# Experts' second layer with the activations as weights and W2 as moving rows; mixing tile reordered on PE, ACT and DVE

**Profiler page.** How to read it: one execution, slowest core, us unless ns; L and a number is a source line. 1 busy time by engine, 2 the same in 40 slices (tenths; PEclk the granted TensorE clock), 3 DMA queues, 4 the chain that set the end, 5 groups by cost and what they waited for, 6 DMA issues and landing times.

```text
span 725.6 us, 14044 instructions
## 1 busy us (share of the span) xinstructions
PE 641.3 (88%) x4512; PEld 573.7 (79%) x4512; DVE 572.1 (79%) x1245; ACT 337.5 (47%) x718; POOL 161.2 (22%) x182
## 2 busy tenths in 40 slices
PE   2699999999999999992358999999999999999993
PEld 2677777777787777771147899999999999999992
DVE  3599999999955656657976968979797979798861
ACT  2611111111134333334004757778695858596841
POOL 4500000000000000002011423526262534445341
PEclk9989999999999999995556999999999999999998
DMA  8800000000000111017005574776769594958511
GB/s 244 235 1 1 0 0 0 0 0 0 1 1 30 43 42 56 30 54 251 9 11 184 175 242 130 244 251 206 251 196 309 173 319 139 302 191 250 199 22 21
DMA packets 43934, 87.37 MB, mean 120 GB/s; under 512 B 2509, under 2 KB 2672, under 8 KB 43907
## 3 DMA queue, kind: packets, MB, share of 16 engines
q1 hardware_dynamic: 40367, 80.80, 33.6%
q0 software_dynamic: 3072, 6.13, 4.1%
q10 hardware_dynamic: 468, 0.10, 0.1%
HBM read 78.85 MB, written 8.18 MB: 120 GB/s over the span
## 4 chain that ended last, share of the span: by engine, by line
PE 62%; DVE 21%; issue 8%; ACT 2%; DVEq 1%; POOL 0%; ACTq 0%; POOLq 0%
PE bank L785 17%; PE bank L786 11%; PE bank L548 9%; PE bank L576 7%; PE bank L658 5%; DVE pre L1517 3%; DVE parts L1479 3%; DVE hid L1492 3%; PE bank L600 3%; PE bank L591 2%; DVE slot1h L1463 1%; DVE X L1288 1%; PE bank L779 1%; DVE n_over L1390 1%; DVE stats L1296 1%
## 5 line engine op out<-in xcount | busy, mean ns | idle before, releaser
L995 ACT ACTIVATE parts<-raw 128x512 fp32r<-128x512 f32 x256 | 142.4, 619 | 33.5 <-PE bank L786 30.3
L785 PE MATMUL bank<-xgT,parts 128*128 128x376 f32 x512 | 151.8, 339 | 3.2 <-DVE pre L1517 1.8
L785 PE MATMUL bank<-hid,parts 128*128 128x376 f32 x512 | 152.2, 339 | 1.3 <-DVE pre L1517 1.3
L786 PE MATMUL bank<-xgT,parts 128*128 128x256 f32 x512 | 144.1, 281 | 0.0
L786 PE MATMUL bank<-hid,parts 128*128 128x256 f32 x512 | 144.0, 281 | 0.0
L1479 DVE TENSOR_TENSOR parts<-raw,parts 128x512 fp32r<-128x512 f32 x192 | 122.8, 681 | 24.3 <-ACT parts L995 23.1
L785 PEld LDWEIGHTS bank<-xgT,parts 128*128 128x128 f32 x512 | 97.3, 190 | 4.1 <-DVE pre L1517 2.3
L785 PEld LDWEIGHTS bank<-hid,parts 128*128 128x128 f32 x512 | 96.2, 188 | 3.7 <-DVE pre L1517 3.1
L786 PEld LDWEIGHTS bank<-xgT,parts 128*128 128x128 f32 x512 | 98.9, 193 | 0.0
L786 PEld LDWEIGHTS bank<-hid,parts 128*128 128x128 f32 x512 | 96.7, 189 | 0.0
L548 PEld LDWEIGHTS bank<-key1h,src_w 128*128 128x128 bf16 x972 | 65.9, 103 | 22.7 <-DVE src_w L1128 11.5
(11 more groups left out here) (245 smaller groups left out, 915.2 us busy)
## 6 DMA issues: line engine op xcount, KB each, us to landing
raw<-in_L_ffn_w_dram SPq DMA_DIRECT2D x64, 1024.0 KB, 6.1
out_dram<-X SPq DMA_DIRECT2D x10, 250.0 KB
xn_rows<-xn_t SPq DMA_DIRECT2D x10, 250.0 KB
X<-in_x_dram SPq DMA_DIRECT2D x1, 2240.0 KB
raw_qk<-in_L_mix_W_qkv_dram SPq DMA_DIRECT2D x1, 2048.0 KB, 8.4
raw_g<-in_L_gnn_W_dram SPq DMA_DIRECT2D x1, 1024.0 KB, 17.5
Wv<-in_L_mix_W_qkv_dram SPq DMA_DIRECT2D x1, 1024.0 KB, 21.0
Wo<-in_L_mix_W_out_dram SPq DMA_DIRECT2D x1, 1024.0 KB, 21.6
```

The source lines that it names most:

```text
L785: mm(ps[:, 0:2 * SLOTS], parts[:, slot, 0, row, cols], moving, start=start, stop=False, skip_group_check=True)
L786: return mm(ps[:, 0:WIDE], parts[:, slot, 1, row, cols], moving[:, 0:WIDE], start=False, stop=stop, skip_group_check=True)
L995: av(parts[:, c % WR, 0, j, :], raw[:, c % WR, j, :], ACT.Copy).then_inc(w_hi_ready, 1)
```

**Timings so far.**

| | before |
|---|---|
| median of 3 runs (lowest, highest) | 727.71 us (727.43, 729.01) |
| the profiled execution: time, span | 727.38 us, 725.6 us |
| busy PE / DVE / ACT / POOL | 641.3 / 572.1 / 337.5 / 161.2 us |
| experts at full pace, 530 to 580 us: busy PE / DVE / ACT | 49.56 / 44.84 / 39.53 of 50 us |
| mixing, 250 to 300 us: busy PE / DVE / ACT | 47.16 / 30.98 / 19.14 of 50 us |
| granted clock of TensorE in both stretches | 1.00 |
| reduction of a first-layer result, DVE, L1517, 128 times | 541 ns each |
| low part of two GELU outputs, DVE, L1492, 64 times | 1119 ns each |
| low part of a row of weights, DVE, L1479, 192 times | 681 ns each |
| sum of y, DVE, L1500 (32 times); weighing of y, DVE, L1506 (8 times) | 353 ns; 738 ns each |

**Task.**

```python
cap = int(CF * T / NE)                      # 187 slots for each of 8 experts
sel_w, sel_idx = jax.lax.top_k(wm.T, cap)   # which nodes an expert takes, and their gate weights
xg = xf[sel_idx]                            # [8, 187, 512]
h = gelu(einsum('ecd,edh->ech', xg, w1) + b1[:, None, :])    # first layer, 512 -> 2048
out = einsum('ech,ehd->ecd', h, w2) + b2[:, None, :]         # second layer, 2048 -> 512
weighted = out * sel_w[..., None]
of = zeros((T, D)).at[sel_idx.reshape(-1)].add(weighted.reshape(-1, D))
```

**Patch.** In the second layer the GELU's outputs (128 slots high; the other 60 slots high and, beside them on the upper 64 columns, their low parts; then the low parts of the first 128) become PE's weights, and whole rows of W2 (512 columns) move. The result stands by slots, in two banks, and needs no turning. The third product of the last 60 slots comes out on partitions 64 to 127 of the second bank and is added by DVE. b2 is loaded for each expert, spread over the partitions, and added by DVE; ACT weighs. Slots are blocked 128 + 59 instead of 96 + 91. The first layer has four banks instead of three. Padding columns of `hid` are zeroed once. In the mixing tile, PE turns the normalized rows after the second half of the aggregation and gates after `attend`; ACT copies them after the two Relus, and DVE takes the logits after its last addition to X.

```diff
-    SB = 96
+    SB, HALF = P, P // 2
     BLOCKS = (slice(0, SB), slice(SB, SLOTS))
-    ROWS = 2 * SB
+    ROWS = SB + HALF
...
-        hid = em("hid", [P, HT, 2 * SLOTS], F32R)
+        hid = em("hid", [P, HT, 2 * ROWS], F32R)
...
 # PE, mix_tile
                 aggregate(t, 0)
-                turn_xn2(t - 1)
                 if not last_one:
                     spread(t + 1)
                 aggregate(t, 1)
+                turn_xn2(t - 1)
+                attend(t)
                 pe.wait_ge(xn2T_ready, t)
                 gate(t - 1)
-                attend(t)
 # PE, experts
-            PH, PX, PO = (bank[0], bank[1], bank[4]), (bank[2], bank[3]), (*bank[5:8], bank[4])
+            PH, PX, PY = (bank[0], bank[1], bank[4], bank[7]), (bank[2], bank[3]), (bank[5], bank[6])
...
-            def turn_out(e):
...
+            def slot_product(q, slot, row):
+
+                w_hi, w_lo = parts[:, slot, 0, row, :], parts[:, slot, 1, row, :]
+                first_hi, rest, first_lo = hid[:, q, 0:SB], hid[:, q, SB:2 * SB], hid[:, q, 2 * SB:]
+                begins, ends = q == 0, q == HT - 1
+                mm(PY[0][:], first_hi, w_hi, start=begins, stop=False)
+                mm(PY[0][:], first_hi, w_lo, start=False, stop=False)
+                mm(PY[0][:], first_lo, w_hi, start=False, stop=ends)
+                mm(PY[1][:], rest, w_hi, start=begins, stop=False)
+                return mm(PY[1][:], rest, w_lo, start=False, stop=ends)
...
-                        pe.wait_ge(y_ready, e * 2 + 2)
...
-                            if q == 2 and not first:
-                                pe.wait_ge(yT_ready, e)
                             for k in range(KD):
-                                last = split_product(PH[q % 3], c % WR, k, j, xgT[:, k, :], k == 0, k == KD - 1)
+                                last = split_product(PH[q % 4], c % WR, k, j, xgT[:, k, :], k == 0, k == KD - 1)
...
-                            for d in range(KD):
-                                if q == 0 and d == KD - 1:
-                                    pe.wait_ge(pre_ready, e * HT + (HT + 2))
-                                last = split_product(PO[d], c % WR, j, d, hid[:, q, :], q == 0, q == HT - 1)
+                            if q == 0 and not first:
+                                pe.wait_ge(y_summed, e * 2)
+                            last = slot_product(q, c % WR, j)
...
-                    if c == 0 and not first:
-                        turn_out(e - 1)
 # ACT, mix_tile: take_xn2(t - 1) moves behind agg_neg and agg_pos. ACT, experts
-            def cross_y(e):
...
+            def load_b2(e):
+                act.dma_start(b2_all[:], b2[ds(e, 1), :].rearrange("e d -> (e d)").partition_broadcast(P)).then_inc(b2_in, 16)
+
+            def weigh_y(e):
+                for c, n in enumerate((SB, HALF)):
+                    act.wait_ge(y_summed, e * 2 + (c + 1))
+                    av(y[0:n, c, :], y[0:n, c, :], ACT.Copy, scale=slot_w[0:n, ds(e, 1), c]).then_inc(y_ready, 1)
...
                     if c == 1 and not first:
-                        take_y(e - 1)
+                        weigh_y(e - 1)
+                        load_b2(e)
 # DVE, mix_tile: logits(t - 1) moves behind the third addition to X. DVE, experts
-                v.tensor_tensor(hid[:, q:q + 2, SLOTS:], gel[:, q % 4:q % 4 + 2, :], hid[:, q:q + 2, 0:SLOTS].bitcast(F32),
+                two = slice(q % 4, q % 4 + 2)
+                v.tensor_tensor(hid[:, q:q + 2, 2 * SB:], gel[:, two, 0:SB], hid[:, q:q + 2, 0:SB].bitcast(F32), ALU.subtract)
+                v.tensor_tensor(hid[:, q:q + 2, ROWS:ROWS + SLOTS - SB], gel[:, two, SB:], hid[:, q:q + 2, SB:SLOTS].bitcast(F32),
                                 ALU.subtract).then_inc(hid_lo_ready, 1)
-            def add_y(e):
...
+            def sum_y(e, n):
+
+                if n == 0:
+                    dve.wait_ge(piece_out, e * NCH + 2 * NCH)
+                    dve.wait_ge(b2_in, e * 16 + 16)
+                    dve.wait_ge(y_free, e + 1)
+                    v.tensor_tensor(y[:, 0, :], PY[0][:], b2_all[:], ALU.add).then_inc(y_summed, 1)
+                elif n == 1:
+                    v.tensor_tensor(y_low[:], PY[1][HALF:P, :], b2_all[HALF:P, :], ALU.add).then_inc(y_low_ready, 1)
+                else:
+                    dve.wait_ge(y_low_ready, e + 1)
+                    v.tensor_tensor(y[0:HALF, 1, :], PY[1][0:HALF, :], y_low[:], ALU.add).then_inc(y_summed, 1)
...
+                        if c == 0 and j < 3 and not first:
+                            sum_y(e - 1, j)
```

More of the change, by code:

```diff
@@ L95, in gps_layer @@
     EARLY, LATE = LEAD + 1, 2
-    assert SLOTS >= CAP and CH == KD and WR == NCH
+    assert ROWS >= SLOTS >= CAP and CH == KD and WR == NCH
     xn2_rows = nc.dram_tensor("xn2_rows", (N, D), F32, kind="Internal").ap()
@@ L116, in gps_layer @@
         b1T = keep("b1T", [P, NE * HT])
-        b2T = keep("b2T", [P, NE * KD])
         gwT = keep("gwT", [P, KD, NE])
@@ L205, in gps_layer @@
         b1_row = first("b1_row", [NE * HT, P])
-        b2_row = first("b2_row", [NE * KD, P])
         second = Region(nc, late)
@@ L256, in gps_layer @@
         xgT = em("xgT", [P, KD, 2 * SLOTS], F32R)
-        yT = em("yT", [P, KD, SLOTS])
-        y_cross = em("y_cross", [P, KD, SLOTS])
         y = em("y", [SB, 2, D])
+        y_low = em("y_low", [HALF, D])
+        b2_all = em("b2_all", [P, D])
         pre = em("pre", [P, 4, SLOTS])
@@ L270, in gps_layer @@
         slot1h = em("slot1h", [TP, 2, T, ROWS], BF16)
-        slot_map = em("slot_map", [VALS, 2, ROWS])
+        slot_map = em("slot_map", [VALS, 2, 2 * SB])
         rows_zeroed = sem("rows_zeroed"); edges_in = sem("edges_in"); x_in = sem("x_in")
@@ L307, in gps_layer @@
         hid_out = sem("hid_out"); pre_ready = sem("pre_ready"); hid_hi_ready = sem("hid_hi_ready")
-        hid_lo_ready = sem("hid_lo_ready"); gelu_done = sem("gelu_done"); y_cross_ready = sem("y_cross_ready"); yT_ready = sem("yT_ready")
-        y_out = sem("y_out"); y_ready = sem("y_ready"); y_stored = sem("y_stored")
+        hid_lo_ready = sem("hid_lo_ready"); gelu_done = sem("gelu_done"); b2_in = sem("b2_in"); y_low_ready = sem("y_low_ready"); y_summed = sem("y_summed")
+        y_ready = sem("y_ready"); y_stored = sem("y_stored")
         EDGE_STEPS, EXP_AT, GEN_STEPS = 8, 2, 9
@@ L437, in _ @@
             g.memset(xg[:], 0.0)
+            g.memset(slot_map[:], 0.0)
+            for at in (SLOTS, ROWS + HALF - (ROWS - SLOTS)):
+                g.memset(hid[:, :, at:at + ROWS - SLOTS].bitcast(F32), 0.0)
             g.iota(vals[:, :, :, 0], [[0, T], [0, NE]], base=0, channel_multiplier=1, allow_small_or_imprecise_dtypes=True)
@@ L457, in add_rows @@
             def add_rows(e):
-                pool.wait_ge(y_ready, 2 * e + 4)
+                pool.wait_ge(y_ready, 2 * e + 2)
                 for c, n in enumerate(FILLED):
@@ L532, in _ @@
                 last.then_inc(pe_setup, 1)
-            pe.wait_ge(small_in, 80)
+            pe.wait_ge(small_in, 64)
             ps = begin(S_SMALL)
             tr(ps[:, 0:NE * HT], b1_row[:], ident[:])
-            tr(ps[:, 128:128 + NE * KD], b2_row[:], ident[0:NE * KD, 0:NE * KD])
             for k in range(KD):
@@ L772, in turn_in @@
                     last.then_inc(xgT_out, 1)
-            def turn_out(e):
-                pe.wait_ge(yT_ready, e + 1)
-                for c in range(2):
-                    for d in range(KD):
-                        last = tr(PX[c][0:BLOCKS[c].stop - BLOCKS[c].start, d * P:(d + 1) * P], yT[:, d, BLOCKS[c]], ident[:])
-                    last.then_inc(y_out, 1)
             def split_product(ps, slot, row, col, moving, start, stop):
@@ L832, in _ @@
             expert(NE - 1, False, True)
-            turn_out(NE - 1)
         @block.scalar
@@ L840, in _ @@
             act.dma_start(b1_row[:], b1.rearrange("e (j p) -> (e j) p", p=P)).then_inc(small_in, 16)
-            act.dma_start(b2_row[:], b2.rearrange("e (j p) -> (e j) p", p=P)).then_inc(small_in, 16)
             act.dma_start(gw_row[:], gate_w).then_inc(small_in, 16)
@@ L877, in _ @@
             av(b1T[:], ps[:, 0:NE * HT], ACT.Copy)
-            av(b2T[:], ps[:, 128:128 + NE * KD], ACT.Copy)
             av(gwT[:, :, :], ps[:, 160:160 + KD * NE].rearrange("p (k e) -> p k e", k=KD), ACT.Copy).then_inc(act_setup, 1)
@@ L946, in mix_tile @@
                     at_hi(t + 1, 0)
-                if not first:
-                    take_xn2(t - 1)
                 if left > 1:
@@ L953, in mix_tile @@
                 av(agg_pos[:], PG[0:TP, :], ACT.Relu).then_inc(agg_parts, 1)
+                if not first:
+                    take_xn2(t - 1)
                 if left > 0:
@@ L982, in _ @@
             av(ex[:], lg[:], ACT.Exp).then_inc(exp_ready, 1)
-            PH, PX, PO = (bank[0], bank[1], bank[4]), (bank[2], bank[3]), (*bank[5:8], bank[4])
+            PX = (bank[2], bank[3])
             def split_hi(e, c, j):
@@ L1000, in x_hi @@
```

(41 more changed lines are left out.)

**Estimate beforehand.** The prediction took PE to bound both experts and mixing; from 727.7 us, +1 for orientation, -7 for turning, -1 for pauses and -3 for mixing gave 717.7 us; it predicted 717.5 us, range 713 to 722.5 us.

**Effect.** The edit cost 14.4% of the run time.

| | before | after |
|---|---|---|
| median | 728.1 us (727.43 to 729.01, 4 runs) | 832.81 us (831.74 to 834.6, 4 runs) |
| ratio, 95% interval | | 1.144 (1.1414 to 1.1466) |
| the profiled execution: time, span | 727.38 us, 725.6 us | 834.6 us, 832.9 us |
| busy PE / DVE / ACT / POOL | 641.3 / 572.1 / 337.5 / 161.2 us | 675.5 / 589.3 / 334.2 / 177.6 us |
| experts, 530 to 580 us: busy PE / DVE / ACT of 50 us | 49.56 / 44.84 / 39.53 | 41.04 / 33.79 / 27.13 |

A forecast was written before the change was run, and what follows sets the result against it.

The forecast's parts named there:

- the new orientation itself gains nothing, +1 us at most: Experts' second layer: 80 products of 512 columns take 18.6 us against 18.4 us before, +1 us at most over eight experts.
- the turning of the results goes and saves 7 us: Experts' second layer: without the eight transposes between pairs of matmuls, 0.88 us saved for each expert, 7.0 us.
- DVE would put no new wait on PE: Experts: DVE's work stays about the same, with 5 us free in 50 and four banks letting it lag longer.
- the way to a slower kernel: First layers: split low parts cost DVE another 0.7 us each, PE waits for banks, about 732 us; slower, chance 0.05.
- small pauses go, 1 us: Turns of layers among the experts: the fourth bank and dropped waits may remove small pauses, 1 us in all.
- the mixing stage gains 3 us: Mixing: additions begin earlier and PE's wait for normalized rows goes, partly returned at the divisors; 0.3 us in ten tiles.

**Why the prediction was wrong.**

The prediction was 717.5 us, faster (its terms add up to 717.7 us). The measured time was 832.8 us, 105 us slower.

**The main cause, for which the prediction had no term: the second block of slots has 59 rows.** The change from blocks of 96 + 91 rows to 128 + 59 also changes the indirect DMAs that gather the rows of an expert and scatter-add its results. The prediction's sum put nothing for them, and no reason. A scatter of 59 rows runs on about one of 16 DMA engines: the last one, with nothing else left to do, took 6.4% of 16 engines' time over 12 us, and 7.0% over 8 us in which no small packet moved. The chain that ended last goes through the scatters: 21.8 of the 52.3 us of an expert are one scatter, from its issue to its landing, on which DVE's sums and then its reductions hang. Beside it PE waited 41.6 us for gathers in seven experts and ran at a granted clock of 0.50 for about 6 us behind each. With the 59 rows moved as 48 + 11, in a third indirect DMA, the kernel took 754.4 us: 78.5 of the 105 us. In the kernel before, blocks of 98 + 89 rows in place of 96 + 91 made it 844.0 us, in one execution. The Trainium skill, page DMA: Bandwidth & Descriptors, section "Why a DMA increments its semaphore by 16 and not by 1", gives as the number of engines the largest divisor up to 16 of the outermost size, so one for 59 rows; the 6.4% and 7.0% agree with it.

**That the new orientation itself gains nothing, +1 us at most, held.** The products of 512 columns start 0.23 us apart at full clock, as was summed.

**That the turning of the results goes and saves 7 us fits what was measured, but was not measured alone.** In the kernel with four repairs (three indirect DMAs, the gathered rows of the second block turned 96 at a time, the gather issued early, the low parts in one instruction) an expert takes 38.1 us where it took 39.2 us before. That kernel took 726.0 us and leaves out the right low parts of the last 60 slots. With the first three repairs and the right low parts it took 734.3 us, 1.0% more than the kernel before.

**The turning of the gathered rows, which has no term in the prediction, became dearer.** Eight transposes of 128 and 60 rows by turns took 1.8 us, those of 96 and 92 rows 0.6 us. Turning 96 rows in place of 60, second blocks first, brought them to 0.75 us and the kernel with three DMAs from 754.4 to 742.3 us. By these lengths, 1.0 us an expert, the transposes are about 8 us of it.

**That DVE would put no new wait on PE failed.** The prediction knew this risk, with an extra cost of 0.7 us for each low part and 2 us an expert, as the way to a slower kernel, and judged it unlikely. The two instructions of a low part take 1.27 and 1.37 us beside POOL and 0.41 and 0.27 us otherwise, on average 1.49 us against 1.17 us of the single one, and a piece of the first layer takes DVE 6.0 us where PE needs 4.6 us. With one instruction again the kernel took 726.0 us instead of 734.3 us: 8.3 us, 1.0 us an expert, where the prediction named some 2 us beyond what is gained. That the fourth bank took up the rest was not tested. While the gather still came late, the same edit gained nothing (754.35 and 754.4 us). The Trainium skill, page SBUF — State Buffer, section "Who interferes with whom", says that a DVE instruction with two inputs in SBUF and a GpSimd instruction that reads SBUF exclude each other for the whole length of one; the trace agrees, as each of the two DVE instructions ends within 0.3 us behind one of POOL's.

**That small pauses go, 1 us, did not hold in the changed kernel.** PE's waits for DVE's reductions rose from 3.1 us in eight to 18.2 us in 28. They went only with all four repairs: from 440 to 730 us the kernel before lists waits of PE of 1.3 and 1.8 us, both for DVE, the repaired one none. In between, PE reached the turning-in ahead of the gather, which POOL issues behind its last subtraction; with the gather issued earlier the kernel with three DMAs took 12.0 us less.

**That the mixing stage gains 3 us was right.** Alone on the kernel before, the new order took 723.7 us against 727.0 us. In the changed kernel PE's waits for the normalized rows are gone, and those for the divisors rose from 1.5 to 3.5 us, as foretold. Which of the moves gives the gain was not told apart.

**What stays open.** With all four repairs the kernel takes 726.0 us, 8.5 us over the prediction. Some parts are located, not explained. In the profiled executions the first aggregation starts at 212.1 to 212.3 us in the three kernels without the experts' change, and at 214.3 to 217.1 us in the seven with it; in the changed kernel the first load of x had DVE waiting 15.6 us, where it was 10.1 us before. From the first aggregation to the end the kernel before took 513.5 us and the repaired one 507.4 us, 6.1 us less where the prediction's terms add up to 10 us. Of what is missing there, the first expert takes 2.2 us (48.9 us, 46.7 us before) and PE's wait for the first gather, now three DMAs, 1.4 us. None of these was tried by itself.

**What to carry to other kernels.**

Treat the row counts of a DMA as part of its cost: a new blocking that looks neutral can turn 91 rows into 59, and here about one of 16 engines was left to move them. When a wait is found, look in the chain for the one that ends last: here PE's wait for the gather stood out, and the scatter set the pace. When one block of a loop is resized, go through everything that takes its length, the transposes and the split elementwise work too, before pricing the part that was meant. And when an edit changes nothing, look whether the time moved from one wait to another, and repeat it with the other wait out of the way: here the same edit gained 0 us and then 8.3 us.

**What the runs showed of the hardware.**

- The DMAs of 59 rows came with about 10,000 more packets on their queue (13,440 against 3,072 before and 3,200 with 48 + 11 rows), for 0.08 MB more in all. With 89 rows small packets rose as well, from 2,509 to 18,502 under 512 B. What they are, no run shows. They are not what takes most of the time: at the end of the changed kernel rows moved at 12 GB/s for 8 us with no small packet among them.
- Issuing such a DMA is dearer too: POOL spent 3.40 us on a scatter of 59 rows and 2.07 us on one of 128 rows just before it; in the kernel before it spent 1.54 us on one of 91 rows.
- Cutting one DVE instruction into two beside a busy POOL cost more than the second one's own 0.27 us: each of the two waited for another of POOL's instructions, 2.6 us in all for what takes 0.7 us alone. The single instruction takes 0.53 us alone and 1.2 to 1.6 us beside POOL.
- A wait of 1.1 to 2.0 us of PE was followed by a stretch at granted clock 0.50 in some experts and not in others; behind each of the seven waits of 5.2 to 6.3 us there was one.
